# Moving a row-wise sum and a row-wise product of a graph layer from GpSimd to VectorE

**Profiler page.** How to read it: one execution, slowest core, us unless ns; L and a number is a source line. 1 busy time by engine, 2 the same in 40 slices (tenths; PEclk the granted TensorE clock), 3 DMA queues, 4 the chain that set the end, 5 groups by cost and what they waited for, 6 DMA issues and landing times. The chain is left out here.

```text
span 1342.3 us, 18205 instructions
## 1 busy us (share of the span) xinstructions
PE 937.1 (70%) x4673; PEld 637.7 (48%) x4673; DVE 1138.8 (85%) x2712; ACT 879.1 (65%) x1976; POOL 951.3 (71%) x928
## 2 busy tenths in 40 slices
PE   1236465565568999888888873377878886899990
PEld 1224333333345666555556642144555653477770
DVE  5879989989999889999999999999999999634440
ACT  1577787777668678677787686688777776521220
POOL 7888888888548877888888864578888732017775
PEclk9657768666669999899999995688888887899995
DMA  4545335333533223432332323335564421467740
GB/s 131 87 94 160 104 110 174 102 116 111 175 118 102 80 101 115 147 104 98 104 131 100 126 69 102 121 115 194 156 197 151 158 96 42 155 199 226 249 159 32
DMA packets 72489, 171.52 MB, mean 128 GB/s; under 512 B 19635, under 2 KB 26315, under 8 KB 72418
## 3 DMA queue, kind: packets, MB, share of 16 engines
q1 hardware_dynamic: 53602, 151.21, 34.9%
q0 software_dynamic: 18816, 19.51, 5.4%
HBM read 105.95 MB, written 71.03 MB: 132 GB/s over the span
## 5 line engine op out<-in xcount | busy, mean ns | idle before, releaser
L942 ACT ACTIVATE work<-x_in,minus_mean_rstd,rstd 128x128 f32<-128x128 f32 x588 | 235.1, 481 | 193.1 <-DVE minus_mean_rstd L1218 193.1
L856 POOL DMA_INDIRECT x_in<-in_x,gather_index x196 | 204.3, 1042 | 64.2 <-issue 63.3
L1021 ACT ACTIVATE h<-x,minus_mean_rstd,rstd 128x128 f32<-128x128 f32 x588 | 234.6, 483 | 0.0
L969 ACT ACTIVATE work<-work,minus_mean_rstd,rstd 128x128 f32<-128x128 f32 x588 | 234.4, 481 | 0.0
L1141 PE MATMUL ps<-h1T,UW 128*128 128x512 f32 x224 | 141.4, 771 | 126.5 <-DVE h1T L1305 126.5
L842 POOL TENSOR_TENSOR x_beta<-x_in,beta_row 128x896 f32<-128x896 f32 x84 | 179.0, 2133 | 8.3 <-DVE x L1275 7.2
L281 DVE BATCH_NORM_STATS2 stats<-x_in 128x6 f32<-128x256 f32 x336 | 140.9, 421 | 32.5 <-DMA x_in<-in_x,gather_index 32.5
L1109 PE MATMUL ps<-ident,h 128*128 128x128 f32 x392 | 64.8, 315 | 124.2 <-ACT h L1021 123.8
L1058 PE MATMUL ps<-uT,W 128*128 128x512 f32 x224 | 106.7, 602 | 56.8 <-ACT uT L962 29.6
L845 POOL TENSOR_TENSOR work<-work,gamma_row 128x896 f32<-128x896 f32 x35 | 75.3, 2152 | 96.7 <-ACT work L969 96.7
L1141 PEld LDWEIGHTS ps<-h1T,UW 128*128 128x128 f32 x224 | 53.6, 258 | 187.6 <-DVE h1T L1305 139.3
(11 more groups left out here) (111 smaller groups left out, 2083.0 us busy)
## 6 DMA issues: line engine op xcount, KB each, us to landing
x_in<-in_x SPq DMA_DIRECT2D x56, 448.0 KB, 3.7
out<-y SPq DMA_DIRECT2D x56, 448.0 KB, 4.2
key_row<-in_keys SPq DMA_DIRECT2D x28, 448.0 KB, 5.7
e_in<-in_e SPq DMA_DIRECT2D x14, 448.0 KB, 6.0
v_scratch<-v SPq DMA_DIRECT2D x14, 448.0 KB, 5.7
edge_part_scratch<-hidden SPq DMA_DIRECT2D x14, 448.0 KB, 6.4
h_src_scratch<-h SPq DMA_DIRECT2D x14, 448.0 KB, 6.8
v_window<-v_scratch SPq DMA_DIRECT2D x14, 448.0 KB, 4.4
```

What stands on the lines that cost most here:

```text
L856: pool.indirect_dma_start(out=X[(s + 3) % 4][:, u, :], out_offset=None, in_=x, in_offset=bass.IndirectOffsetOnAxis(ap=IX[n % 2][:, u:u + 1 ...
L942: ins = act.activation(W[s % 4][:, u, :], X[s % 4][:, u, :], ACT.Relu, bias=nb[:, 0, u:u + 1], scale=rs[:, 0, u:u + 1])
L969: ins = act.activation(W[(s - 2) % 4][:, u, :], W[(s - 2) % 4][:, u, :], ACT.Identity, bias=nb[:, 1, u:u + 1], scale=rs[:, 1, u:u + 1])
L1021: ins = act.activation(H1[q % 2][:, u, :], Z[q % 4][:, u, :], ACT.Relu, bias=nb[:, 2, u:u + 1], scale=rs[:, 2, u:u + 1])
```

**Starting point.**

| what | before |
|---|---|
| time, median of 3 runs | 1345.75 us (1345.01 to 1346.95) |
| time of the profiled execution | 1344.09 us |
| its span in the profile | 1342.3 us |
| DVE busy | 1138.8 us (85%) |
| POOL busy | 951.3 us (71%) |
| PE busy, ACT busy | 937.1 us (70%), 879.1 us (65%) |
| DVE busy from 0 to 1141 us, sum of the 17 windows | 1056.1 us |
| POOL gathers into `x_in` (L856) | 196 of 1042 ns, 0.30 us of issue ahead of most |
| DVE chain steps of L1215 into `chain` | 176, 62.0 us in all, 352 ns each |
| DVE first chain step (L1205) | 88 of 176 ns |

**Reference program.**

```python
h = relu(layernorm(x))
u = segment_sum(h[src], dst) + segment_sum(edge_attr, dst)
out = relu(u @ W1 + b1) @ W2 + b2 + h
normed = (out - mean(out)) * rsqrt(var(out) + 1e-5)
x = x + normed * gamma + beta          # gamma, beta: one value for each feature
h = relu(layernorm(x))                 # second layer begins
messages = silu(concat(h[src], edge_attr) @ mw1 + mb1)
agg = segment_sum(messages, dst)
x = x + silu(concat(h, agg) @ uw1 + ub1) @ uw2 + ub2
```

**Change tried.** The sum with beta and every product with gamma are made on DVE. The product's step is tick q+4 for all tiles, and the sum stands just ahead of it, for a tile of another age. The rule that chose between the two engines and one semaphore are gone, and POOL waits for an earlier gather before it writes that gather's index tile again.

```diff
-    def mul_on_pool(q):
-        return kinds[q] == DENSE and q >= src_span - 2 and (q % 2 == 1 or q < MSG0 - 2 or q > NQ - 8)
...
             def step(t):       # POOL
...
-                if exists(s - 1):
-                    wait_x(pool, t, x_loaded, x_gathered, 1)
-                    if s >= 5:
-                        pool.wait_ge(z_done, t.at(lambda q: q - 3, 1))
-                    pool.tensor_tensor(XB[(s - 1) % 4][:], X[(s - 1) % 4][:], each(BT), ALU.add).then_inc(x_beta, 1)
-                if exists(s - 3) and mul_on_pool(s - 3):
-                    pool.wait_ge(n_done, t.at(lambda q: q + 1, 3))
-                    pool.tensor_tensor(W[(s - 3) % 4][:], W[(s - 3) % 4][:], each(GM), ALU.mult).then_inc(mul_done, 1)
...
+                    if n >= 2:
+                        pool.wait_ge(x_gathered[n % 2], t.at(lambda q: 16 * G * ((count(q, SRC, DST) - 1) // 2), -3))
...
                 chain(t, 7)       # DVE
 
-                if exists(s - 4) and not mul_on_pool(s - 4):
+                if exists(s - 1):
+                    dve.tensor_tensor(XB[(s - 1) % 4][:], X[(s - 1) % 4][:], each(BT), ALU.add).then_inc(x_beta, 1)
+                if exists(s - 4):
                     dve.wait_ge(n_done, t.at(lambda q: q + 1, 4))
-                    dve.tensor_tensor(W[s % 4][:], W[s % 4][:], each(GM), ALU.mult).then_inc(dve_mul_done, 1)
+                    dve.tensor_tensor(W[s % 4][:], W[s % 4][:], each(GM), ALU.mult).then_inc(mul_done, 1)
...
                     if j == 3 and exists(s - 4):
-                        if mul_on_pool(s - 4):
-                            dve.wait_ge(mul_done, t.at(pool_muls, 4))
-                        else:
-                            dve.wait_ge(dve_mul_done, t.at(lambda q: q + 1 - pool_muls(q), 4))
+                        dve.wait_ge(mul_done, t.at(lambda q: q + 1, 4))
                         dve.wait_ge(x_beta, t.at(lambda q: q + 1, 4))
```

More of the change, by code:

```diff
@@ L143, in stores @@
         return sum(16 for i in range(q % 2, min(q + 1, NQ), 2) if kinds[i] in which)
-    def mul_on_pool(q):
-        return kinds[q] == DENSE and q >= src_span - 2 and (q % 2 == 1 or q < MSG0 - 2 or q > NQ - 8)
-    def pool_muls(q):
-        return sum(mul_on_pool(i) for i in range(q + 1))
     def dense_row(q):
@@ L323, in gnn_program @@
         mul_done = sem("mul_done")
-        dve_mul_done = sem("dve_mul_done")
         z_done = sem("z_done")
@@ L830, in _ @@
             pool.wait_ge(tables_in, 16 * len(TABLES))
+            pool.wait_ge(consts_in, 16 * len(CONSTS))
             last_node = pool.to_reg(N - 1)
@@ L835, in step @@
                 s = t.s
-                if s == 1:
-                    pool.wait_ge(consts_in, 16 * len(CONSTS))
-                if exists(s - 1):
-                    wait_x(pool, t, x_loaded, x_gathered, 1)
-                    if s >= 5:
-                        pool.wait_ge(z_done, t.at(lambda q: q - 3, 1))
-                    pool.tensor_tensor(XB[(s - 1) % 4][:], X[(s - 1) % 4][:], each(BT), ALU.add).then_inc(x_beta, 1)
-                if exists(s - 3) and mul_on_pool(s - 3):
-                    pool.wait_ge(n_done, t.at(lambda q: q + 1, 3))
-                    pool.tensor_tensor(W[(s - 3) % 4][:], W[(s - 3) % 4][:], each(GM), ALU.mult).then_inc(mul_done, 1)
                 if is_kind(s + 3, SRC, DST):
```

**Forecast.** DVE was taken to bound the ticks: 176 us of standing removed against 128 us of work added, net about 48 us, plus 15 to 20 us of idle time; total put at 65 us, giving 1281 us, range 1252 to 1308.

**After the run.** The kernel now needs 8.2% less time.

| | before | after |
|---|---|---|
| time, median of 4 executions (range) | 1345.51 us (1345.01 to 1346.95) | 1235.72 us (1234.59 to 1236.83) |
| profiled execution: time, span | 1344.09, 1342.3 us | 1235.22, 1233.4 us |
| DVE busy | 1138.8 us | 1052.3 us |
| POOL busy | 951.3 us | 768.3 us |

The ratio of the times is 0.9182 with a 95% interval of 0.9166 to 0.9198; 110 us are gone. (The table ahead of the prediction has the median of the first three executions of the kernel before.)

A forecast was written before the change was run, and what follows sets the result against it.

The forecast's parts named there:

- busy for 48 us less: DVE over the whole kernel: 176 us of standing removed against 128 us of added work, net about 48 us.
- 15 to 20 us of idle time: Source tiles being gathered: POOL loses two sums of 2.13 us per pair of ticks, giving back 15 to 20 us.
- 176 us of standing: DVE's small steps held by POOL's whole-tile work: about 216 us of standing, 40 left, some 176 us go.
- four groups of small chain steps: DVE lines L1213, L1211, L1207 and L1215: standing of 68, 52, 64 and 32 us, about 216 us together.
- 40 us left: Standing on DVE allowed to remain beside the 14 sums of x and h and some small copies: 40 us.
- The work added: DVE gains 84 sums and 35 products of 1.08 us each, 128 us.
- Indexes and tiles come free no later than before.: The gathers' indexes and tiles are not delayed, as the first activation already ends the wait; no size given.
- The cap by PE: While destination tiles run, PE, 82 to 91% busy, may cap the gain there; no size given.
- The way to a slower kernel: Standing only moves to other POOL instructions: 100 us vanish against 128 added, about 1370 us; chance of slower 0.06.

**Why the prediction was right in direction and too small.**

The forecast was 1281 us with a range of 1252 to 1308; the kernel took 1235.72 us. The direction and the two mechanisms that it named, a hold on VectorE (DVE) and a full queue on GpSimd (POOL), were right, and the terms of the sum were too small. It forecast that DVE would be busy for 48 us less, and would get back 15 to 20 us of idle time while source tiles are gathered; 86.4 and 21.6 us were measured. The step that failed is the first of these terms, above all the 176 us of standing that it took to go: 204.8 us went.

**The main cause.** POOL's tile-wide sums and products held DVE's other instructions, and with them on DVE that hold is gone. Call standing time what DVE's instructions took beyond the shortest of their group, counting excesses of 0.25 us and more: it fell from 231.5 to 26.7 us. DVE's busy time fell by 86.4 us, so its own work grew by the other 118.4. What shows that it is the hold: the changed kernel with an unread tile sum put back on POOL in each tick took 1371 us, 135 us more, with 148.6 us of standing. With one unread indirect gather in that sum's place, nearly the same load for POOL but no hold (19.4 us of standing), it took 1284 us. The stage in which destination tiles are gathered and the one of dense tiles alone then took 1 and 6 us more than in the changed kernel, where the unread sum cost 45 and 35 us, 42 and 33 of them as busy time of DVE. These two stages carry 76 of the 109 us by which the profiled span fell.

**The second cause.** While source tiles are gathered, POOL's queue was a limit as well: that stage lost 37 us, 21.6 of them idle time of DVE. The run with the unread gather shows that the queue is enough: this stage went back from 303 to 345 us (before: 340) although DVE stood for nothing there. The prediction's claim, that DVE waits there for gathers behind the sums, was right, and its 15 to 20 us was an estimate without a row behind it that came near 21.6. Over the whole program DVE's idle time fell by 22.5 us. That this is so close to the stage's own figure is chance: the beginning had 8.9 us more idle time, the destination and dense stages 3.5 and 7.2 us less, for reasons that no run separated.

**The term that failed: 176 us of standing removed.** It was built from four groups of small chain steps on DVE, 216 us in the kernel before, less 40 us left for the 14 sums of x and h that stay on POOL and for small copies.
- The 216 us missed 15 us that fell on the key comparisons; the whole was 231.5 us. With the unread sum 57.0 us fell on these comparisons, so the share of a group changes with the program, and the hold is to be looked for in every group, not in those where it was first seen.
- The 40 us left over was a guess; 26.7 us stayed, 25.6 of them beside the sums of x and h, and none beside POOL's copies. The trace before had 33.2 us beside those sums, so it would have given a nearer figure. Together the term is 29 us too small.

**The work added: 128 us forecast, 118.4 found.** The 119 operations take 1.08 us each by their records, but the next instruction begins 1.00 us after: records of neighbours overlap. In this kernel, where DVE runs back to back, the distance between starts is the price. This and the term above make up the 38 us between 48 and 86.4.

**"Indexes and tiles come free no later than before."** The beginning was outside this argument and became later. Besides the lines shown, the change moves one of POOL's waits:

```diff
             pool.wait_ge(tables_in, 16 * len(TABLES))
+            pool.wait_ge(consts_in, 16 * len(CONSTS))
...
-                if s == 1:
-                    pool.wait_ge(consts_in, 16 * len(CONSTS))
```

So POOL waits for the constants ahead of its first gather, where it used to wait in a later tick. POOL's timeline before and after shows the first copy of a gather's indexes:

```profile
4.65 0.19 POOL L849 COPY gather_index<-src_index 128x7 int32<-128x7 int32 x1 [2.19 <-DMA edge_row_in_scratch<-in_edge_row]
```
```profile
11.73 0.19 POOL L835 COPY gather_index<-src_index 128x7 int32<-128x7 int32 x1 [9.28 <-DMA bias_rows<-in_ub]
```

The first tile's second residual came 10.6 us later, a loss that the 109 us are already net of. That the wait alone causes all of it was not tried; the copy itself is 7.1 us later.

**The cap by PE did not come.** TensorE (PE) was named as a possible limit while destination tiles run. That stage became 38.7 us shorter with PE busy for 307.8 of 359.0 us and DVE for 343.2.

**The way to a slower kernel did not come.** It was that standing would only move to POOL's other instructions, such as its indirect starts. In the changed kernel DVE stood for at most 1.1 us during them.

**What to carry to other kernels.**

Before work is given to GpSimd to relieve VectorE, compare what it takes there with what it costs VectorE anyway. Here a tile sum ran 2.13 us on GpSimd and held VectorE for 1.5 to 2.0 us on average (122 us of standing for 84 sums put back alone, 164 us in the kernel before), and it costs VectorE 1.00 us when VectorE makes it. The sign in this profile was a small VectorE instruction whose group's mean is two to five times that of its like, and which ends when a GpSimd instruction ends: a step of 0.17 us took 2.45 us and ended 0.05 us after a sum on GpSimd. When work leaves one engine, read each stage for its own limit, since here the same change freed VectorE in two stages and GpSimd's queue as well in a third, and look for every group that the hold can touch.

The Trainium skill (Perfetto Trace Analysis, Optimizing Scalar/DVE Operations) warns that offloading between these two engines might not help because they share a port. This case agrees: the change that undid such an offload gave 8.2%.

**What the runs showed that was not expected.**

GpSimd's indirect starts take longer beside VectorE's tile operations. Timeline after the change, DVE and POOL, in order of start:

```profile
285.83 1.97 POOL L865 DMA_INDIRECT slot_of_node_scratch<-map_value,map_index  x1 [0.30 <-issue]
...
285.84 1.08 DVE L1234 TENSOR_TENSOR work<-work,c_row 128x896 f32<-128x896 f32 x1
...
286.95 1.08 DVE L1238 TENSOR_TENSOR x_beta<-x_in,beta_row 128x896 f32<-128x896 f32 x1
...
287.95 1.08 DVE L1241 TENSOR_TENSOR work<-work,gamma_row 128x896 f32<-128x896 f32 x1
...
288.11 1.80 POOL L865 DMA_INDIRECT slot_of_node_scratch<-map_value,map_index  x1 [0.30 <-issue]
```

A start of 1.0 us takes 1.8 to 2.0 us beside the tile operations with two SBUF inputs that now follow one another on DVE. Of the 588 starts 90 took over 1.4 us, against 38 before, and such operations ran during 0.72 of their time on average, against 0.18 for the others. The gathers into `x_in` went from 1042 to 1196 ns each. That is load on POOL in the stage where its queue was a limit, so part of what the sums left free there was taken up again. It goes mostly with the sum: with the sum with beta alone moved to DVE 80 starts took over 1.4 us and the gathers 1199 ns, with the products alone moved 46 and 1066 ns.

Zeros written by GpSimd in each tick in the sum's place (1365 us), which read nothing, held VectorE's tensor_scalar steps (604 ns against 196) and left its two-input steps at 177 to 180 ns, while the unread sum, which reads two tiles, stretched both kinds (705, and 210 to 243 ns). The batch statistics, with one input, took 418 to 424 ns on average in every kernel here, held or not. Two engines may also be close to a limit at once: with two unread indirect gathers a tick (1370 us) POOL's queue bounded the destination stage too, at 394.2 us, with DVE idle for 65.3 of them.
